# Spreading a shared network's matmul tiles differently around a router's threshold search

## The chip, the cores and the metric

The kernel runs on one core of one Trainium2 chip. The metric is the device time of one execution in microseconds, the median of several runs; lower is better. Matmuls run on TensorE (PE in the profile; PEld are its weight loads), elementwise work on VectorE (DVE), ScalarE (ACT) and GpSimd (POOL), and SyncE (SP) issues most DMAs. Each engine works through its own instructions in the order in which they are written and waits at semaphores for the others.

## What is computed

A decoder layer on 2048 tokens of 256 features: self-attention, cross-attention to 1601 context rows, and a feed-forward stage, each followed by a layer norm. The change lies where the second ends and the third begins. The third, cut to what matters:

```python
logits = flat_x @ gate_w.T                      # 2048 x 16
scores = softmax(logits).T                      # one row for each of 16 experts
topk_weight, topk_idx = top_k(scores, 256)      # each expert takes its 256 best tokens
xg = flat_x[topk_idx]
h  = gelu(xg @ Wg.T) * (xg @ Wu.T)              # 1024 hidden features
eo = (h @ Wd.T) * topk_weight[..., None]
flat_out = zeros.at[topk_idx].add(eo)
shared = (gelu(x @ Sg.T) * (x @ Su.T)) @ Sd.T   # every token, 512 hidden features
x = layernorm(x + flat_out + shared)
```

## The kernel before

The stages run one after the other on every engine: projections, self-attention, cross-attention, the last output rows of cross-attention (`cross_output`), and `route_and_experts`.

**The router.** `cross_output` ends with transposes of the normalised rows (`turn_x2`, L1487), two row tiles at a time. Then TensorE makes the logits (L1908) and transposes them (L1914); VectorE and ScalarE make the softmax; TensorE transposes the probabilities (L1919). The 256th largest probability of each expert is found by bisection on the bits of a float, 30 steps (`BITS`). In a step VectorE compares all probabilities with a candidate and counts (L2114), TensorE adds the counts of the partitions that belong to one expert (a matmul of one column, L1926), and VectorE keeps or drops the bit and sets the next (L2116, L2118). Then come scans on VectorE that number the chosen tokens (L2131 to L2144), a transpose (L1938), one-hot tables (L2154), 32 list matmuls (L1944) and eight that put the token numbers in place (L1951). GpSimd gathers the token rows of experts 0 and 1 by these numbers (L1745, L1752).

**The shared network.** It is cut into 16 gate-up tiles (512 tokens by 128 hidden features) and 16 down tiles (128 tokens). A gate-up tile is four TensorE *pieces* of 512 columns (two for gate, two for up, L1837); ScalarE then takes the gelu and copies the up half (L2009, L2010), and GpSimd multiplies the two (L1780). A down tile is four *parts* of 256 columns (L1846); ScalarE copies it out (L2015) and GpSimd adds it to the rows (L1784). The order of the tiles is `shared_order()`: six gate-up tiles, then down and gate-up tiles in turns, at the end the last down tiles. Gate-up tiles use two pairs of PSUM banks in turns, so tile 2 may begin only when ScalarE has taken tile 0 (`s_gu_taken`).

**What sets the order.** TensorE has nothing of its own to do while VectorE routes, so pieces and parts are put between its routing matmuls by hand: `shared_beside(pe, quarters)` issues the next ones of the order until a budget is used up, where a piece counts two quarters and a part one. The budgets stand at each call; whatever is left after the routing follows in one run (`shared_beside(pe, 1000)`), then the transposes of expert 0's rows, the last two down tiles, and the experts.

```python
while quarters > 0:
    piece = next(left, None)
    if piece is None:
        return
    shared_piece(pe, *piece)
    quarters -= 2 if piece[0] == "gate_up" else 1
```

**The experts' weights.** Gate, up and down of an expert are loaded raw (1 MB each) and split into a high and a low half, in twelve portions of 512 columns: ScalarE writes the high half (L1973), VectorE subtracts (L2047). Expert 0's are loaded by SyncE ahead of the router. ScalarE splits a portion after each of the last twelve shared tiles (`FIRST_SPLITS`); VectorE makes the low halves after the token numbers, five portions, then expert 0's rows, then seven. SyncE loads expert 1's weights only after it has stored the rows that GpSimd's last addition completes. GpSimd goes through the shared tiles in the same order, and after down tile 6 (`GATHER_AFTER`) waits for the token numbers and gathers.

Of the kernel before, what the change touches and what calls it, by code (L numbers as in the profile page):

```python
# [42 lines left out]
QT = BLK // P  # L43
# [1402 lines left out]
def cross_output(nc, s):  # L1446

    with ExitStack() as ctx:
# [3 lines left out]
        def sem(name):  # L1452
            return s.semaphores.enter_context(nc.semaphore(name))
# [13 lines left out]
        z_ready = sem("co_z")  # L1467
# [13 lines left out]
        def turn_x2(pe, n):  # L1481
            pe.wait_ge(s.x2_made, 2 * n + 2)
            if n >= len(banks):
                pe.wait_ge(x2T_taken, n - len(banks) + 1)
            for k in range(KD):
                for j in range(2):
                    mm = pe.transpose(banks[n % len(banks)][:, 2 * k + j, :], s.act[:, 2 * n + j, k * P:(k + 1) * P], s.ident[:, :])  # L1487
            mm.then_inc(x2T_ready, 1)
# [3 lines left out]
        def on_tensor(pe):  # L1492
            for i in range(QT):
                for k in range(KD):
                    mm = pe.transpose(turned[i // 2][:, i % 2, k, :], s.ctx[:, EARLY_OUT + i, k * P:(k + 1) * P], s.ident[:, :])
                if i % 2:
                    mm.then_inc(turned_ready, 1)
            turn_x2(pe, 3)
            for i in range(QT):
                pe.wait_ge(turned_taken, i // 2 + 1)  # L1500
                if i >= 2:
                    pe.wait_ge(z_ready, i - 1)
                for k in range(KD):
                    mm = pe.matmul(y[i % 2][:, 0:D], turned_sb[:, i, k, :], s.w_out[:, k, :], start=(k == 0), stop=(k == KD - 1))
                mm.then_inc(y_ready, 1)
            for n in range(4, EARLY_OUT // 2):
                turn_x2(pe, n)
            pe.wait_ge(s.r_loaded, 64)
            pe.wait_ge(x2T_taken, QT // 2)
            s.shared_beside(pe, 8)  # L1510
            for n in range(EARLY_OUT // 2, NT // 2):
                turn_x2(pe, n)

# [41 lines left out]
def shared_order():  # L1555

    tiles = [("gate_up", u) for u in range(6)]
    for v in range(NT):
        tiles.append(("down", v))
        if 6 + v < NB * ST:  # L1560
            tiles.append(("gate_up", 6 + v))
    return tiles


def route_and_experts(nc, s):

    with ExitStack() as ctx:
# [13 lines left out]
        W_ALL = W_PIECES * len(WEIGHTS)  # L1581
# [14 lines left out]
        SHARED = shared_order()  # L1596
        GATHER_AFTER = SHARED.index(("down", 6))
        ROWS_AFTER = SHARED.index(("down", NT - 3))
        FIRST_SPLITS = len(SHARED) - W_ALL
        assert HALF * E == P and R * R == CAP and R * HALF == P  # L1600
        with ExitStack() as early:
            def sb_early(name, shape, dt=F32):
# [115 lines left out]
        def split_pieces(e, p, first, last, split):  # L1718

            for n in range(first, last):  # L1720
                name, c = WEIGHTS[n // W_PIECES], slice(n % W_PIECES * PIECE, (n % W_PIECES + 1) * PIECE)
                split(name, W_ALL * e + n, s.w_raw[name][:, c], w_parts_at[p][name][:, 0, c], w_parts_at[p][name][:, 1, c])
# [130 lines left out]
        def shared_beside(pe, quarters):  # L1853
# [6 lines that stand above are left out]
# [3 lines left out]
        def on_tensor(pe):  # L1863
# [57 lines left out]
            mm.then_inc(probsT_ready, 1)  # L1921
            pe.wait_ge(same_made, 1)
            for nth in range(BITS):
                shared_beside(pe, 2)
                pe.wait_ge(compared, nth + 1)
                pe.matmul(count_ps, same[:, :], count[:, :], start=True, stop=True).then_inc(counted, 1)  # L1926
            shared_beside(pe, 2)
# [39 lines left out]
        def on_scalar(act):  # L1967
            def split_rows(e, p):
                act.wait_ge(xT_ready, e + 1)
                act.copy(xgT[:, p, 0, :, :], x_ps[:, :, :]).then_inc(x_high, 1)  # L1970
# [33 lines left out]
            def shared_tile(kind, at):  # L2004
                if kind == "gate_up":
                    act.wait_ge(s_gu_ready, at + 1)
                    if at >= 2:
                        act.wait_ge(s_h_ready, at - 1)
                    act.activation(s_gelu[:, at % 2, :], g_ps[at % 2], ACT.Gelu)  # L2009
                    act.copy(s_up[:, at % 2, :], u_ps[at % 2]).then_inc(s_gu_taken, 1)  # L2010
                else:
                    act.wait_ge(s_y_ready, at + 1)
                    if at >= QT:
                        act.wait_ge(acc_ready, at - QT + 1)
                    act.copy(s_down[:, at % QT, :], y_ps[at % 2]).then_inc(s_y_taken, 1)  # L2015
# [3 lines left out]
            for k, (kind, at) in enumerate(SHARED):  # L2019
                shared_tile(kind, at)  # L2020
                n = k - FIRST_SPLITS
                if n >= 0:
                    if n % W_PIECES == 0:
                        act.wait_ge(s.w_loaded[WEIGHTS[n // W_PIECES]], 16)
                    split_pieces(0, 0, n, n + 1, split)
                if k == ROWS_AFTER:
                    split_rows(0, 0)
# [311 lines left out]
```

## Time and profile before

| | |
|---|---|
| median of 3 runs | 1331.45 us (1329.27 to 1331.63) |
| the profiled execution, its time | 1334.15 us |
| its span | 1332.2 us |
| TensorE busy in the span | 1254.7 us, 94% |
| VectorE, ScalarE, GpSimd busy | 77%, 65%, 21% |
| mean granted TensorE clock | 0.969 |

Cross-attention ends at about 893 us, the search runs from 912 to 952, the list matmuls begin at 969, the shared tiles end at about 1011, and the experts take the rest. The page has a line for each engine; the timeline lists instructions, or runs of like instructions, with the idle time of the engine ahead of them and what ended it in brackets. The granted clock is a share of 2.4 GHz.

### The profile page before, as it was taken

How to read it: one execution, taken by the hardware profiler on the slowest of the kernel's cores; microseconds unless marked ns; L12 is line 12 of the kernel's file. 1: busy time of each engine (PE TensorE's matmuls, PEld its weight loads, DVE VectorE, ACT ScalarE, POOL GpSimd, SP SyncE). 2: the span in 40 equal slices, each digit the busy share in tenths (PEclk: the TensorE clock that was granted, in tenths of full speed). 3: DMA queues.
4: the chain of work that ended last, by engine and by line, in shares of the span. 5: the costliest groups of instructions: out<-in, count | busy, mean ns of one | idle time of the engine just before them, and what ended most of it. 6: DMA issues, size and time to landing. Idle time of an engine off the chain costs nothing.

```text
span 1332.2 us, 25793 instructions
## 1 busy us (share of the span) xinstructions
PE 1254.7 (94%) x9870; PEld 835.1 (63%) x9870; DVE 1031.6 (77%) x1697; ACT 868.1 (65%) x1665; POOL 281.1 (21%) x430
## 2 busy tenths in 40 slices
PE   6999999988999999999999999998898999999990
PEld 4889889963444444444444444452458999999990
DVE  4578777866899999999999998346834888888863
ACT  3566767722688888888888888652225666666750
POOL 0025354523001100000000000013242333333323
PEclk8999999989799999999999999999998999999995
DMA  7920020063043300000000000122014666766634
GB/s 244 228 29 1 1 57 1 1 85 103 14 55 49 49 2 2 2 2 1 2 2 2 1 2 2 49 88 75 16 33 158 199 209 217 220 209 194 196 84 134
DMA packets 40657, 100.71 MB, mean 76 GB/s; under 512 B 7672, under 2 KB 23860, under 8 KB 34292
## 3 DMA queue, kind: packets, MB, share of 16 engines
q1 hardware_dynamic: 33900, 88.10, 22.1%
q0 software_dynamic: 6144, 8.65, 3.7%
q10 hardware_dynamic: 520, 2.67, 1.6%
q8 instruction: 64, 1.05, 0.3%
q14 instruction: 29, 0.24, 0.1%
HBM read 81.03 MB, written 18.12 MB: 74 GB/s over the span
## 4 chain that ended last, share of the span: by engine, by line
PE 88%; DVE 6%; ACT 3%; DMA 1%; POOL 1%; issue 1%; SPq 0%; DVEq 0%; POOLq 0%; ACTq 0%
PE o_ps L1256 17%; PE gu_ps L89 14%; PE e_ps L1271 11%; PE a_ps L1194 10%; PE d_ps L89 7%; PE scores L89 6%; PE y L89 6%; PE gu_ps L1837 3%; PE turned L670 2%; PE d_ps L1846 2%; PE pj L89 1%; PE e_ps L1168 1%; ACT xprobs L1350 1%; DVE chunk_max L1362 1%; PE pj L257 1%; PE a_ps L1217 1%
## 5 line engine op out<-in xcount | busy, mean ns | idle before, releaser
L1362 DVE TENSOR_REDUCE chunk_max<-a_ps 128x2 f32<-128x800 f32 (+1 forms) x512 | 481.1, 988 | 55.0 <-PE a_ps L1194 48.4
L1350 ACT ACTIVATE xprobs<-e_ps 128x512 f32<-128x512 f32 (+1 forms) x832 | 451.0, 596 | 101.3 <-PE e_ps L1271 95.4
L1256 PE MATMUL o_ps<-xprobs,cv 128*32 128x256 f32 (+1 forms) x3328 | 267.3, 393 | 4.7 <-ACT xout_sb L1338 3.9
L1194 PE MATMUL a_ps<-k_stack,q_stack 50*128 50x400 f32 (+1 forms) x768 | 155.9, 392 | 0.0
L1271 PE MATMUL e_ps<-q_stack,k_stack 52*128 52x512 f32 (+1 forms) x624 | 145.9, 449 | 0.0
L1256 PEld LDWEIGHTS o_ps<-xprobs,cv 128*32 128x32 f32 (+1 forms) x3328 | 65.7, 108 | 124.3 <-issue 69.9
L1194 PEld LDWEIGHTS a_ps<-k_stack,q_stack 50*128 50x128 f32 x768 | 73.2, 184 | 73.5 <-issue 39.5
L89 PE MATMUL gu_ps<-xgT,w_parts_gate 128*128 128x256 f32 x768 | 114.9, 286 | 4.3 <-DVE e_product L2069 3.4
L89 PE MATMUL gu_ps<-xgT,w_parts_up 128*128 128x256 f32 x768 | 114.2, 285 | 0.0
L1271 PEld LDWEIGHTS e_ps<-q_stack,k_stack 52*128 52x128 f32 (+1 forms) x624 | 68.1, 180 | 60.6 <-ACT xprobs L1350 45.0
L89 PEld LDWEIGHTS gu_ps<-xgT,w_parts_gate 128*128 128x128 f32 x768 | 103.0, 195 | 4.9 <-DVE e_product L2069 3.6
L1134 POOL CAST max_part<-neg_max 128x16 fp32r<-128x16 f32 x16 | 3.1, 196 | 483.1 <-DVE neg_max L1370 483.1
L1993 ACT ACTIVATE e_gelu<-gu_ps 128x256 f32<-128x256 f32 x128 | 49.1, 384 | 85.5 <-PE gu_ps L89 85.3
L89 PEld LDWEIGHTS gu_ps<-xgT,w_parts_up 128*128 128x128 f32 x768 | 102.6, 194 | 0.0
L89 PE MATMUL y<-v,probsT 128*128 128x256 f32 x768 | 100.6, 284 | 0.4 <-DVE probsT L851 0.2
L89 PE MATMUL d_ps<-w_parts_down,e_hidden 128*128 128x256 f32 x768 | 95.9, 284 | 0.0
L89 PE MATMUL scores<-kT,q_tile 128*128 128x512 f32 x384 | 95.1, 396 | 0.0
L89 PEld LDWEIGHTS y<-v,probsT 128*128 128x128 f32 x768 | 92.6, 189 | 0.8 <-DVE probsT L851 0.8
L89 PEld LDWEIGHTS d_ps<-w_parts_down,e_hidden 128*128 128x128 f32 x768 | 93.1, 192 | 0.0
L89 PEld LDWEIGHTS scores<-kT,q_tile 128*128 128x128 f32 x384 | 70.3, 190 | 13.4
L2069 DVE TENSOR_TENSOR e_product<-e_gelu,gu_ps 128x256 f32<-128x256 f32 x128 | 53.7, 420 | 31.9 <-ACT e_gelu L1993 31.8
L2047 DVE TENSOR_TENSOR w_parts_gate<-w_raw_gate,w_parts_gate 128x512 fp32r<-128x512 f32 x64 | 46.5, 728 | 28.4 <-ACT w_parts_gate L1973 25.5
(262 smaller groups left out, 1811.7 us busy)
## 6 DMA issues: line engine op xcount, KB each, us to landing
w_raw_gate<-in_wg SPq DMA_DIRECT2D x16, 1024.0 KB, 5.2
w_raw_up<-in_wu SPq DMA_DIRECT2D x16, 1024.0 KB, 4.7
w_raw_down<-in_wd SPq DMA_DIRECT2D x16, 1024.0 KB, 4.9
q_stack<-q_parts SPq DMA_DIRECT2D x18, 256.0 KB, 9.7
k_parts<-cv SPq DMA_DIRECT2D x2, 1602.0 KB
q_parts<-q_part SPq DMA_DIRECT2D x6, 512.0 KB, 3.4
k_stack<-k_parts SPq DMA_DIRECT2D x6, 400.5 KB
k_stack<-k_parts ACTq DMA_DIRECT2D x6, 400.5 KB
```

What stands on the lines that cost most here:

```text
L89: mm = pe.matmul(out, stationary[a], moving[b], start=(start and n == 0), stop=(stop and n == 2))
L670: mm = pe.transpose(turned[g % 2][:, j, :], probs[:, c * P:(c + 1) * P], s.ident[:, :])
L1194: mm = pe.matmul(a_ps[place["chunk", c] % 2][:, BLK * ab:BLK * ab + b - a], queries(s, n, p)[rows, qt * P:(qt + 1) * P], s.k_stack[p // 4] ...
L1256: mm = pe.matmul(o_ps[VW * h:VW * (h + 1), at], s.cv[0:rows, j, G * g + h, :], probs[0:rows, (it * STEPS + j) % 2, h, at], start=(j == 0 a ...
L1271: pe.matmul(e_ps[at % 3][0:keys, :], s.k_stack[p // 4][rows, p % 4, j * P:j * P + keys], queries(s, n, p)[rows, :], start=True, stop=True) ...
L1350: act.activation(probs[0:rows, (it * STEPS + j) % 2, h, :], e_ps[at % 3][0:rows, :], ACT.Exp).then_inc(exp_done, 1)
L1362: dve.tensor_reduce(chunk_max[:, it % 2, 2 * pair:2 * pair + 2, qt, quarter], a_ps[at % 2][:, :].rearrange("p (a n) -> p a n", a=2)[:, :, ...
L1837: mm = pe.matmul((g_ps, u_ps)[a][at % 2], (s.sg_sb, s.su_sb)[a][:, k, i * P:(i + 1) * P], s.actT[:, k, n * BLK:(n + 1) * BLK], start=(k == ...
L1846: mm = pe.matmul(y_ps[at % 2], s_hidden[:, n % 2, part, q * P:(q + 1) * P], s.sd_sb[:, part, :], start=(part == 0), stop=(part == ST - 1))
L1993: act.activation(gelu[:, i % 2, :], gu_ps[i % 4][:, 0, :], ACT.Gelu).then_inc(g_taken, 1)
L2047: dve.tensor_tensor(low, raw, high.bitcast(F32), ALU.subtract).then_inc(w_low, 1)
L2069: dve.tensor_tensor(product[:, i % 2, :], gelu[:, i % 2, :], gu_ps[i % 4][:, 1, :], ALU.mult).then_inc(h_ready, 1)
```

## The change

Three edits. Ahead of the last two `turn_x2`, TensorE is given a budget of 4 quarters more, behind a wait for VectorE's last output rows (`z_ready`). In the search, every second step's budget is 3 quarters instead of 2. And ScalarE begins to split expert 0's weights twelve tiles earlier, after the ninth shared tile instead of the twenty-first.

```diff
@@ cross_output, on_tensor
             s.shared_beside(pe, 8)
+            pe.wait_ge(z_ready, QT)
+            s.shared_beside(pe, 4)
             for n in range(EARLY_OUT // 2, NT // 2):
                 turn_x2(pe, n)
@@ route_and_experts
-        FIRST_SPLITS = len(SHARED) - W_ALL
+        FIRST_SPLITS = len(SHARED) - 2 * W_ALL
@@ on_tensor
             for nth in range(BITS):
-                shared_beside(pe, 2)
+                shared_beside(pe, 2 + nth % 2)
                 pe.wait_ge(compared, nth + 1)
@@ on_scalar
                 n = k - FIRST_SPLITS
-                if n >= 0:
+                if 0 <= n < W_ALL:
```

A budget of 3 is used up by two pieces, by a piece and a part, or by three parts; when one quarter is left and the next is a piece, the piece is still issued. Since the pieces come from one running order, an added budget moves all later pieces forward too.

TensorE's order around the router, before (`gu_ps0` and `gu_ps2` hold the gate and up half of tiles 0 and 2, `gu_ps1` and `gu_ps3` of tile 1; L1908 are the logits, L1914 their transposes, L1919 the transposes of the probabilities, L1926 a count):

```order
L1837 MATMUL gu_ps0<-activationsT,s_gate 128x512 x2
L1837 MATMUL gu_ps2<-activationsT,s_up_w 128x512 x2
L1487 MATMUL x2T0<-ident,activations 128x128 x4
L1487 MATMUL x2T1<-ident,activations 128x128 x4
L1908 MATMUL small_ps<-activationsT,gate 32x512 x8
L1837 MATMUL gu_ps1<-activationsT,s_gate 128x512
L1914 MATMUL xg_ps<-ident,gate_logitT 128x128 x4
L1837 MATMUL gu_ps1<-activationsT,s_gate 128x512
L1837 MATMUL gu_ps3<-activationsT,s_up_w 128x512 x2
L1919 MATMUL small_ps<-ident,gate_probs 128x128 x2
L1837 MATMUL gu_ps0<-activationsT,s_gate 128x512
L1926 MATMUL small_ps<-gate_count,gate_same 128x1
```

And now (the lines of `route_and_experts` have moved by two):

```order
L1839 MATMUL gu_ps0<-activationsT,s_gate 128x512 x2
L1839 MATMUL gu_ps2<-activationsT,s_up_w 128x512 x2
L1839 MATMUL gu_ps1<-activationsT,s_gate 128x512 x2
L1487 MATMUL x2T0<-ident,activations 128x128 x4
L1487 MATMUL x2T1<-ident,activations 128x128 x4
L1910 MATMUL small_ps<-activationsT,gate 32x512 x8
L1839 MATMUL gu_ps3<-activationsT,s_up_w 128x512
L1916 MATMUL xg_ps<-ident,gate_logitT 128x128 x4
L1839 MATMUL gu_ps3<-activationsT,s_up_w 128x512
L1839 MATMUL gu_ps0<-activationsT,s_gate 128x512 x2
L1921 MATMUL small_ps<-ident,gate_probs 128x128 x2
L1839 MATMUL gu_ps2<-activationsT,s_up_w 128x512
```

Two pieces of tile 1 now stand ahead of the last row transposes, and the first two pieces of tile 2, which stood behind the transposes of the probabilities, now stand ahead of them.

TensorE's order in a stretch of the search, before: one piece or two parts between two counts.

```order
L1926 MATMUL small_ps<-gate_count,gate_same 128x1
L1837 MATMUL gu_ps3<-activationsT,s_up_w 128x512
L1926 MATMUL small_ps<-gate_count,gate_same 128x1
L1846 MATMUL d_ps0<-s_down_w,gate_s_hidden 128x256 x2
L1926 MATMUL small_ps<-gate_count,gate_same 128x1
L1846 MATMUL d_ps0<-s_down_w,gate_s_hidden 128x256 x2
L1926 MATMUL small_ps<-gate_count,gate_same 128x1
```

Now, three of the four steps of a pattern that repeats from step 12 to the end of the search:

```order
L1928 MATMUL small_ps<-gate_count,gate_same 128x1
L1839 MATMUL gu_ps2<-activationsT,s_up_w 128x512 x2
L1928 MATMUL small_ps<-gate_count,gate_same 128x1
L1848 MATMUL d_ps1<-s_down_w,gate_s_hidden 128x256 x2
L1928 MATMUL small_ps<-gate_count,gate_same 128x1
L1848 MATMUL d_ps1<-s_down_w,gate_s_hidden 128x256 x2
L1839 MATMUL gu_ps1<-activationsT,s_gate 128x512
L1928 MATMUL small_ps<-gate_count,gate_same 128x1
```

Every second step holds two pieces, or two parts and a piece. Behind the list matmuls, the old order has 21 pieces and 44 parts left (one piece, five times a down tile and a gate-up tile, six down tiles), the new one 11 and 32 (three pieces, two times a down tile and a gate-up tile, six down tiles). TensorE's order from the list matmuls on, before:

```order
L1944 MATMUL xg_ps<-gate_hot 128x128 x32
L1837 MATMUL gu_ps2<-activationsT,s_up_w 128x512
L1951 MATMUL small_ps<-gate_lists,gate_spread 128x32 x8
L1846 MATMUL d_ps1<-s_down_w,gate_s_hidden 128x256 x4
L1837 MATMUL gu_ps1<-activationsT,s_gate 128x512 x2
L1837 MATMUL gu_ps3<-activationsT,s_up_w 128x512 x2
```

And now:

```order
L1946 MATMUL xg_ps<-gate_hot 128x128 x32
L1839 MATMUL gu_ps1<-activationsT,s_gate 128x512
L1953 MATMUL small_ps<-gate_lists,gate_spread 128x32 x8
L1839 MATMUL gu_ps3<-activationsT,s_up_w 128x512 x2
L1848 MATMUL d_ps0<-s_down_w,gate_s_hidden 128x256 x4
```

The list matmuls stand ten pieces and twelve parts later in the shared network's order than before.

## Rows read from the trace of the kernel before

**Rows 1.** The page, busy time of the engines (share of the span, instructions):

```profile
PE 1254.7 (94%) x9870; PEld 835.1 (63%) x9870; DVE 1031.6 (77%) x1697; ACT 868.1 (65%) x1665; POOL 281.1 (21%) x430
```

**Rows 2.** Chain of waits, end of the shared tiles: start, duration, what

```profile
999.93 6.91 PE d_ps L1846 x32
...
1011.21 1.30 POOL activations L1784
...
1013.27 7.48 DMA w_raw_gate<-in_wg
...
1022.51 7.28 PE gu_ps L89 x36
...
1035.98 11.52 PE gu_ps L89 x96
```

**Rows 3.** Timeline of TensorE in the tail: start, duration, instruction (two for a piece)

```profile
991.17 1.88 PE L1837 MATMUL gu_ps<-activationsT,s_gate 128*128 128x512 f32 x4
992.89 1.88 PE L1837 MATMUL gu_ps<-activationsT,s_up_w 128*128 128x512 f32 x4
```

**Rows 4.** Timeline of TensorE around the router; in brackets idle time and releaser

```profile
903.07 1.30 PE L1487 MATMUL x2T<-ident,activations 128*128 128x128 f32 x8 [1.56 <-DVE activations L1541]
...
909.15 1.88 PE L1837 MATMUL gu_ps<-activationsT,s_up_w 128*128 128x512 f32 x4
911.08 0.44 PE L1919 MATMUL small_ps<-ident,gate_probs 128*128 128x128 f32 x2
912.36 1.10 PE L1837 MATMUL gu_ps<-activationsT,s_gate 128*128 128x512 f32 x2 [0.84 <-ACT gate_s_up L2010]
913.29 0.17 PE L1926 MATMUL small_ps<-gate_count,gate_same 128*128 128x1 bf16 x1
```

**Rows 5.** Timeline of TensorE in the search, counts alone

```profile
916.53 0.18 PE L1926 MATMUL small_ps<-gate_count,gate_same 128*128 128x1 bf16 x1
...
917.68 0.18 PE L1926 MATMUL small_ps<-gate_count,gate_same 128*128 128x1 bf16 x1
...
950.15 0.18 PE L1926 MATMUL small_ps<-gate_count,gate_same 128*128 128x1 bf16 x1
...
952.05 0.18 PE L1926 MATMUL small_ps<-gate_count,gate_same 128*128 128x1 bf16 x1 [0.75 <-DVE gate_mask L2114]
```

**Rows 6.** Timeline of GpSimd and VectorE, gate_cand's durations (min/median/max), TensorE's waits

```profile
950.18 1.27 POOL L1780 TENSOR_TENSOR gate_s_hidden<-gate_s_gelu,gate_s_up 128x512 f32<-128x512 f32 x1 [5.32 <-ACT gate_s_up L2010]
...
950.56 0.91 DVE L2118 SCALAR_TENSOR_TENSOR gate_cand<-gate_dropped,gate_cand 128x1 int32<-128x1 int32 x1
...
L2118 DVE SCALAR_TENSOR_TENSOR gate_cand<-gate_dropped,gate_cand x29: 158/159/1107, 913.7 to 950.6; 128x1 int32<-128x1 int32 x29
...
PE small_ps L1926 <- DVE gate_mask L2114: 5.4, 7, 1.0
```

**Rows 7.** Timeline of ScalarE around the router

```profile
909.85 1.28 ACT L2009 ACT_TABLE_LOAD   x1
...
911.63 0.58 ACT L2010 COPY gate_s_up<-gu_ps 128x512 f32<-128x512 f32 x1
```

**Rows 8.** VectorE's scans by tile: durations in ns, min/median/max

```profile
L2131 DVE TENSOR_TENSOR_SCAN gate_seen<-gate_mask x2: 666/679/692, 953.8 to 954.5; 128x256 f32<-128x256 bf16 x2
```

**Rows 9.** TensorE's timeline at the lists; table by stretch (busy times, PEclk, DMA)

```profile
969.38 2.47 PE L1944 MATMUL xg_ps<-gate_hot 128*128 128x128 f16 x32 [1.91 <-DVE gate_hot L2154]
...
970.50:971.00 0.50, 0.50 (x10) 0.50 (x7) 0.00 (x0) 0.00 (x0) 0.00 (x0) 0.65 0.00 0
971.00:974.00 3.00, 3.00 (x19) 1.78 (x18) 0.51 (x2) 0.30 (x1) 0.00 (x0) 0.50 0.00 0
974.00:974.50 0.50, 0.50 (x3) 0.45 (x3) 0.11 (x1) 0.50 (x2) 0.00 (x0) 0.94 0.00 0
```

**Rows 10.** Timeline of GpSimd, from the gather to the next multiplication

```profile
982.37 0.19 POOL L1745 COPY load_numbers<-token 128x2 uint32<-128x2 uint32 x1
...
989.24 1.28 POOL L1780 TENSOR_TENSOR gate_s_hidden<-gate_s_gelu,gate_s_up 128x512 f32<-128x512 f32 x1
```

## The prediction

> **What bounds the kernel now.** Read the page first: TensorE is busy 94% of the span [rows 1], so almost every microsecond that its queue gives back is a microsecond of the kernel, unless another wait takes its place. The change touches only the stretch from 898 to 1023 us. There I read the chain of waits: from 975 us the shared network's matmuls follow each other without a gap; the last one releases GpSimd's last addition, that one SyncE's store and load of expert 1's weights (7.48 us), and these the experts [rows 2]. All of this hangs on when TensorE is through with the shared tiles: if they end earlier by X, the loads, the stall of 3.4 us behind them and all later experts move by X. The prices there: two gate-up pieces take 992.89 - 991.17 = 1.72 us [rows 3], a piece 0.86; sixteen down parts take 6.91 us [rows 2], a part 0.43.
>
> Ahead of that stretch TensorE is not the limit, and the timelines show where it waits. Before the router it idles 1.56 us for the last normalised rows, and 0.84 us in front of tile 2's first piece, for ScalarE's copy of tile 0 [rows 4]. In the search a plain step takes 917.68 - 916.53 = 1.15 us from count to count; a step in which GpSimd multiplies a tile takes 952.05 - 950.15 = 1.90 [rows 5], because VectorE's candidate step lasts 0.91 us in place of 0.16, up to GpSimd's end. TensorE waited for the comparison so 7 times, 5.4 us [rows 6]. A piece and its count alone need 913.29 - 912.36 + 0.04 = 0.97 us [rows 4], so a plain step leaves TensorE only 0.18 us free and a stalled one 0.92.
>
> **The change part by part.** The sum is made at the point where TensorE ends the shared tiles, as a difference to the profiled execution (1334.15 us, span 1332.2); I apply it to the median of the runs, 1331.45, which is 0.2% lower.
>
> 1. Tail, -13.8 us. Behind the list matmuls the old order has 21 gate-up pieces and 44 down parts, the new one 11 and 32. Ten pieces at 0.86 and twelve parts at 0.43 leave: 8.6 + 5.2 = 13.8. This is gapless TensorE time, so it counts in full.
>
> 2. Ahead of the router, +2.3 us. Tile 1's two gate pieces (1.72 us) fill the idle 1.56 us before the transposes: at most 0.2 late, taken as 0. But they move every later piece two places forward. The six quarters between the logits' and the probabilities' transposes were tile 1's last three pieces; now they are tile 1's last one and tile 2's first two. Tile 2 reuses tile 0's banks and waits for ScalarE's copy of tile 0, which ScalarE makes behind the exponential and a table load of 1.28 us, ending at 912.2 [rows 7]. So TensorE would be through at about 909.2 and stand until 912.36, then do two pieces, and the probabilities, ready for the transpose at 911.08 [rows 4], are turned at 912.36 + 1.72 = 914.1. VectorE's first comparison follows, and the first count comes at 912.56 + 3.0 = 915.6 (the comparison that the old one waited with was over at 912.5) in place of 913.29: +2.3. Behind the waiting TensorE stands the whole search; ScalarE and GpSimd go on. What covers it? Nothing: VectorE has no other work.
>
> 3. The search, +5.2 us. Before, its 29 steps took 952.05 - 913.29 = 38.76 us [rows 4, 5]. Now thirteen of them hold two pieces or as much, 0.97 + 0.86 = 1.83 us; two hold a piece and a part, 0.97 + 0.43 = 1.40; fourteen stay at 1.15. Sum 23.8 + 2.8 + 16.1 = 42.7: +3.9. The stalls of VectorE do not add to this as before. Before, GpSimd's multiplication began 950.18 - (950.15 - 1.15) = 1.18 us after the count that follows a tile's last piece; it takes 1.27, and the next count comes 0.60 after its end (952.05 - 950.18 - 1.27 [rows 5, 6]): 3.05 us, in which now a step of 1.15 and one of 1.83 lie anyway, 2.98. Behind two pieces the count follows the last one 0.18 sooner, so such a pair ends 0.07 to 0.25 late; six or seven times, at most: +1.3. Bounds: all stalls hidden, +3.9; none hidden, seven times 0.75 more, +9.1. I take +5.2, near the lower end, because in the new order a two-piece step stands next to five of the seven tile ends.
>
> 4. The route behind the search, +0.7 us. A tile now ends with the search, so GpSimd's multiplication falls on VectorE's scans (0.67 to 0.69 us each [rows 8]); before, none did. No row shows a scan beside GpSimd. Bounds: 0, as for the comparison, never lengthened, and 1.27, a whole multiplication [rows 6]; I take half, about what the candidate step lost. The Trainium skill (SBUF — State Buffer, section "Who interferes with whom") has VectorE instructions with two SBUF inputs contend with a GpSimd instruction that reads SBUF; the scan is one, and by that it loses up to the rest of the multiplication.
>
> 5. The clock, +1.7 us. Part 2 makes TensorE idle some 3.1 us at one place. After an idle 1.91 us at 969.38 the granted clock fell to 0.65, 0.50 and 0.94 of 2.4 GHz (its lower level is 1.2) from 970.5 to 974.5 [rows 9]: 0.35 + 3.0 + 0.06 = 3.4 us at half, 1.7 lost. After the longer idle at 1022.5, 36 matmuls took 7.28 us in place of 36 x 0.12 = 4.32 [rows 2]: 3.0 lost. After 1.56 us [rows 4] nothing fell. I take the smaller drop and keep 0 and 3.0 as bounds. The old drop at 970 and the one at 1022 stay, since the idle before them does.
> The Trainium skill (TensorE: Matmul & The Clock Gate, section "HAM oscillation — how this bites in real kernels") warns of idle gaps that bring the half rate back each time; it speaks against the change here, and a change that only adds matmuls in idle time would by it gain the clock instead of losing it.
>
> 6. The splits. ScalarE's twelve copies move from the tail into the search, where it has room; VectorE may then take five halves right behind the lists, but the sixth still stands behind expert 0's rows, and expert 1's load behind GpSimd's last addition. So 0: what ScalarE saves ahead of the rows' split ends in the wait for expert 1's weights.
>
> Sum: -13.8 + 2.3 + 5.2 + 0.7 + 1.7 = -3.9, so 1327.6 us.
>
> **The rivals.**
> *No drop of the clock.* The idle could fall so that the clock holds, as after 1.56 us. -3.9 - 1.7 = -5.6: 1325.9. Against it: every idle of 1.9 us or more that I read was followed by a drop. *The larger drop*, as at 1022: -2.6, 1328.9.
> *The stalls do not hide.* If GpSimd's multiplications hold VectorE in steps with one piece, the search costs +9.1 in place of +5.2, and the gain is gone: 1331.5. For it: more tiles pass through GpSimd in the same search. Much the same comes out if GpSimd falls behind: it now reaches its gather (989.24 - 982.37 = 6.9 us [rows 10]) before the tokens exist, stands there, and then owes four multiplications and three additions, 4 x 1.27 + 3 x 0.7 = 7.2, together 14.1 us, before down tile 12, which TensorE reaches 15.5 us after the tokens (ten pieces and four down tiles, 8.6 + 6.9). The slack of 1.4 decides; 2 us more on GpSimd would cost 0.6.
> *Slower: the clock stays down through the search.* Pieces at 1.2 GHz make every step TensorE's: the gain of 5.6 is eaten after 11.2 us at half, and 17 us would give 1331.45 - 5.6 + 8.5 = 1334.4. For it: many short idles in the search's one-piece steps, and behind 1022.5 the drop outlived a second stretch. Against: the old search, with longer idles, kept the full clock, and at half the steps have no idle left.
> *It does not do what it says.* The splits may be worth nothing, as in 6; this is in the sum already.
>
> **How the numbers follow.** Forecast 0.40; larger drop 0.17; no drop 0.20; stalls or GpSimd's lag 0.16; clock down long 0.07. A measurement can tell 0.2%, 2.7 us, from no change. Faster by more: the forecast, no drop, and a third of the larger drop: 0.65. Slower by more: 0.07. Same: 0.28. The range takes in no drop with most stalls hidden (-13.8 + 2.3 + 3.9 + 0.6 = -7.0, 1324.4) and the stalls that do not hide (1331.5); it leaves out the slow rival and whatever is below: 1324.4 to 1331.6.
>
> **What would show it.** In the new timeline: a wait of TensorE for ScalarE's copy of about 3 us in front of tile 2's first piece and ahead of the probabilities' transposes; the first count near 915.6; odd steps of 1.8 us and even ones of 1.15, the last count near 959.5; behind the lists 27 to 28 us of TensorE in place of 41; GpSimd waiting for the tokens; a granted clock of 0.50 near 913. If the wait before the transposes is short, part 2 is wrong and the gain nearer 8; if two-piece steps take well over 2 us, part 3 is.

## The result, and the profile after

| | before | changed |
|---|---|---|
| median of 5 runs each, side by side | 1329.87 us (1326.93 to 1331.63) | 1323.32 us (1320.37 to 1324.11) |
| ratio, 95% interval | | 0.9940 (0.9924 to 0.9957) |
| the profiled execution, its time and span | 1334.15, 1332.2 us | 1324.11, 1322.0 us |
| its mean granted clock | 0.969 | 0.973 |

The change takes 6.5 us off, where 3.9 were forecast: 1323.3 us in place of 1327.6, faster as said, but below the range. Of the 4.3 us between the two figures, 1.6 come from the base: the forecast stands on a median of 1331.45, beside which the same kernel now has 1329.87. The rest, 2.7 us, lies in the terms.

The engines on the page after (busy time, share of the span, instructions; it answers to [rows 1]), then the chain of waits from the list matmuls on, which answers to [rows 2] (start, duration, what):

```profile
PE 1249.6 (95%) x9870; PEld 832.6 (63%) x9870; DVE 1026.8 (78%) x1697; ACT 868.6 (66%) x1665; POOL 282.6 (21%) x430
```

```profile
977.80 1.96 PE xg_ps L1946 x32
...
993.00 6.91 PE d_ps L1848 x32
...
1004.28 0.94 POOL activations L1786
1005.99 6.37 DMA w_raw_gate<-in_wg
...
1021.66 4.05 PE d_ps L89 x30
```

The chain is the old one, from the shared tiles over GpSimd's last addition and expert 1's load to the experts. Three pieces of it got shorter: the lists' own matmuls, the addition and the load. In TensorE's timelines the row transposes of expert 0, the end of the wait in expert 0 (1022.51 us before [rows 2]) and expert 1's first gate-up matmuls lie so, first in the kernel before, then in the changed one:

```profile
1006.67 0.60 PE L1870 MATMUL xg_ps<-ident,xg 128*128 128x128 f32 x4
...
1035.82 0.88 PE L89 MATMUL gu_ps<-xgT,w_parts_gate 128*128 128x256 f32 x6
```

```profile
999.74 0.60 PE L1872 MATMUL xg_ps<-ident,xg 128*128 128x128 f32 x4
...
1014.11 0.98 PE L89 MATMUL gu_ps<-xgT,w_parts_gate 128*128 128x256 f32 x6 [1.92 <-DVE e_product L2071]
...
1018.53 0.60 PE L1872 MATMUL xg_ps<-ident,xg 128*128 128x128 f32 x4
...
1021.66 4.05 PE L89 MATMUL d_ps<-w_parts_down,e_hidden 128*128 128x256 f32 x30 [0.38 <-DVE e_hidden L2053]
...
1025.54 0.88 PE L89 MATMUL gu_ps<-xgT,w_parts_gate 128*128 128x256 f32 x6
```

The 36 gate-up matmuls behind that wait took 7.28 us before, at the lower clock; now they are through in 1018.53 - 1014.11 = 4.4, and TensorE comes to wait 0.38 us for VectorE instead.

TensorE's timeline around the router, which answers to [rows 4], and the table by stretch (busy times, granted clock third from the end):

```profile
900.26 1.88 PE L1839 MATMUL gu_ps<-activationsT,s_gate 128*128 128x512 f32 x4
901.98 1.30 PE L1487 MATMUL x2T<-ident,activations 128*128 128x128 f32 x8
...
911.17 3.78 PE L1839 MATMUL gu_ps<-activationsT,s_gate 128*128 128x512 f32 x4 [2.95 <-ACT gate_s_up L2012]
914.75 0.64 PE L1921 MATMUL small_ps<-ident,gate_probs 128*128 128x128 f32 x2
...
916.88 0.21 PE L1928 MATMUL small_ps<-gate_count,gate_same 128*128 128x1 bf16 x1
```

```profile
910.00:911.00 1.00, 0.00 (x0) 0.00 (x0) 0.00 (x0) 0.99 (x3) 0.00 (x0) 0.69 0.02 2
911.00:917.00 6.00, 5.83 (x10) 2.39 (x10) 0.92 (x3) 1.10 (x3) 2.49 (x2) 0.50 0.19 22
917.00:918.00 1.00, 1.00 (x4) 0.54 (x3) 0.79 (x4) 0.00 (x0) 0.00 (x0) 0.89 0.00 0
```

The wait of 2.95 us for ScalarE's copy is there, and so is the lower of the clock's two levels (0.50 of 2.4 GHz): it sets in towards the end of the wait and lasts for some 6.8 us.

In the search, the counts around one tile end (answers to [rows 5]), the waits of TensorE from 912 to 965 us (total, times, longest), and the start of the lists (answers to [rows 9]):

```profile
955.03 0.17 PE L1928 MATMUL small_ps<-gate_count,gate_same 128*128 128x1 bf16 x1
...
956.20 0.18 PE L1928 MATMUL small_ps<-gate_count,gate_same 128*128 128x1 bf16 x1
...
958.25 0.18 PE L1928 MATMUL small_ps<-gate_count,gate_same 128*128 128x1 bf16 x1
...
961.24 0.17 PE L1928 MATMUL small_ps<-gate_count,gate_same 128*128 128x1 bf16 x1
```

```profile
PE small_ps L1928 <- DVE gate_mask L2116: 0.2, 1, 0.2
```

```profile
977.80 1.96 PE L1946 MATMUL xg_ps<-gate_hot 128*128 128x128 f16 x32 [0.59 <-DVE gate_hot L2156]
```

A plain step is 956.20 - 955.03 = 1.17 us, the step after it 2.05, with GpSimd's multiplication inside. The old 5.4 us of waits for comparisons [rows 6] are down to 0.2. Ahead of the lists TensorE now stands 0.59 us in place of 1.91, and the 32 list matmuls take 1.96 us in place of 2.47: no drop of the clock there.

By stages, between the starts of the same rows in the two profiled executions (the first shared piece starts at 897.91 us before and at 896.82 after):

| stage | before | after | difference | forecast |
|---|---|---|---|---|
| first shared piece to first count | 15.38 | 20.06 | +4.68 | +2.3, clock +1.7 |
| first to last count | 38.76 | 44.36 | +5.60 | +5.2 |
| last count to lists | 17.33 | 16.56 | -0.77 | +0.7 |
| lists to expert 0's row transposes | 37.29 | 21.94 | -15.35 | -13.8 |
| row transposes to issue of expert 1's load | 6.60 | 6.25 | -0.35 | 0 |
| issue to the end of TensorE's wait in expert 0 | 9.24 | 8.12 | -1.12 | 0 |
| from there to expert 1's gate-up | 13.31 | 11.43 | -1.88 | 0 |

That sums to -9.2 us, more than the medians show, because the profiled execution of before lies near the long end of its runs. How much of a single execution is chance can be read from the runs: they list a span and a mean granted clock each, and the two go together. Among 72 runs of the kernel before, the companions of the experiments below, they go from 1322.9 us at 0.976 to 1333.5 us at 0.969. Span times clock is the time that the execution would take with the clock always up, if all time at half rate held TensorE up; it is an estimate, since a drop that falls on idle time costs nothing. The rest of the span is what the clock took. All kernels of this text (the edits of e1 to e11 stand in the next section), means over their runs (± is the standard error):

| kernel | runs | span | span x clock | lost to the clock |
|---|---|---|---|---|
| before | 72 | 1327.6 | 1292.3 ± 0.1 | 35.4 |
| changed, with e10_again | 17 | 1320.4 | 1283.9 ± 0.3 | 36.5 |
| e1_early | 12 | 1328.5 | 1291.1 ± 0.2 | 37.4 |
| e2_search | 12 | 1321.4 | 1284.6 ± 0.3 | 36.9 |
| e3_splits | 12 | 1328.3 | 1291.6 ± 0.3 | 36.8 |
| e4_no_early | 6 | 1319.6 | 1284.0 ± 0.4 | 35.6 |
| e5_filled | 12 | 1327.3 | 1289.9 ± 0.3 | 37.4 |
| e6_tile0 | 6 | 1316.2 | 1281.1 ± 0.4 | 35.1 |
| e7_gather | 12 | 1328.4 | 1289.1 ± 0.3 | 39.3 |
| e8_place | 6 | 1318.9 | 1283.3 ± 0.5 | 35.6 |
| e9_more | 6 | 1314.9 | 1280.7 ± 0.4 | 34.2 |
| e11_no_splits | 9 | 1321.4 | 1284.3 ± 0.3 | 37.1 |

So the change is worth -8.3 ± 0.3 us with the clock up; the forecast had -5.6. The clock takes 1.1 ± 0.6 of it back (35.4 ± 0.4 against 36.5 ± 0.4), where 1.7 were forecast. That part is not shown to differ from nothing: the runs of before lie on three chips, which lost 34.6, 35.2 and 36.5 us on average, and twelve of the 17 runs of the changed kernel lie on the last of these, where they lost 36.4.

### The profile page after: what moved, and what is told of

Same layout as the page of the kernel before. It is cut to its first block, busy times and chain, and to the rows that moved or that the text cites. A ratio compares the mean times of both kernels' runs of the same rounds, so it can differ in the third digit from the quotient of the medians.

```text
span 1322.0 us, 25792 instructions
## 1 busy us (share of the span) xinstructions
PE 1249.6 (95%) x9870; PEld 832.6 (63%) x9870; DVE 1026.8 (78%) x1697; ACT 868.6 (66%) x1665; POOL 282.6 (21%) x430
## 3 DMA queue, kind: packets, MB, share of 16 engines
q10 hardware_dynamic: 520, 2.67, 1.6%
HBM read 81.03 MB, written 18.12 MB: 75 GB/s over the span
## 4 chain that ended last, share of the span: by engine, by line
PE 88%; DVE 5%; ACT 3%; DMA 1%; issue 1%; POOL 1%; SPq 0%; DVEq 0%; POOLq 0%; ACTq 0%
PE o_ps L1256 18%; PE gu_ps L89 13%; PE e_ps L1271 11%; PE a_ps L1194 10%; PE d_ps L89 7%; PE y L89 7%; PE scores L89 6%; PE gu_ps L1839 4%; PE turned L670 2%; PE d_ps L1848 2%; PE pj L89 1%; ACT xprobs L1350 1%; DVE chunk_max L1362 1%; PE pj L257 1%; PE a_ps L1217 1%
## 5 line engine op out<-in xcount | busy, mean ns | idle before, releaser
L776 ACT CAST probsT<-turned 128x512 fp32r<-128x512 f32 x64 | 38.1, 596 | 37.2 <-PE turned L670 37.2
```

The source lines that it names most:

```text
L776: act.copy(probsT[:, 0, 4 * g:4 * g + 4, :], turned[g % 2][:, :, :]).then_inc(probsT_high, 1)
```

## The experiments

The rival theories: (a) the prediction's steps hold and only sizes are off; (b) the idle ahead of the lists and in expert 0 shrank, and the clock drops behind it went away; (c) VectorE's route got shorter because GpSimd does less beside it; (d) the earlier splits are worth something after all.

**One edit at a time.** `e1_early` is the kernel before with the first edit, `e2_search` with the second, `e3_splits` with the third, `e4_no_early` with the second and third:

```diff
 e1_early
+            pe.wait_ge(z_ready, QT)
+            s.shared_beside(pe, 4)
 e2_search
-                shared_beside(pe, 2)
+                shared_beside(pe, 2 + nth % 2)
 e3_splits
-        FIRST_SPLITS = len(SHARED) - W_ALL
+        FIRST_SPLITS = len(SHARED) - 2 * W_ALL
```

> Only the first edit: two pieces more ahead of the last row transposes, search and splits as before. Behind the list matmuls 20 pieces and 42 parts stand, in place of 21 and 44: -1.7 us. By the prediction's steps (wait of about 3 us for ScalarE's copy of tile 0 ahead of the probabilities' transposes +2.3, clock +1.7, old drops stay): +2.3 us against the kernel before. By the stage as the profile of the changed kernel has it (+4.7 from the first shared piece to the first count): +3.0 us. Rival, the wait is harmless because it lies beside the softmax: -1.7 us.

> Only the second edit: three quarters in every second step of the search. Behind the list matmuls 12 pieces and 32 parts stand, in place of 21 and 44: -9 x 0.86 - 12 x 0.43 = -12.9 us. By the prediction's steps: search +5.2, route +0.7, the two old clock drops stay: -7.0 us. By the rival that forms on the changed kernel's profile (search +5.8, route -0.9, and TensorE's idle ahead of the lists is short enough that the old drop of 1.7 us goes): -9.7 us; if the drop at expert 0 goes as well, another -3.0. The profile tells them apart: granted clock 0.50 behind the start of the lists and of expert 0's second run of gate-up, or not.

> Only the third edit: expert 0's splits on ScalarE from twelve tiles earlier. By the prediction: 0, since expert 0 and expert 1's load hang on GpSimd's last addition. Rival: the splits are what shortened TensorE's idle ahead of expert 0's second run of gate-up (3.39 us before, 1.92 after) and so what took the clock drop there away: -1.5 to -4.5 us.

> The changed kernel without its first edit (search and splits alone). Against the changed kernel one piece more stands behind the lists, +0.86. By the prediction's steps the first edit cost 2.3 + 1.7 ahead of the router: this kernel is 3.1 us faster than the changed one, -7.0 against the kernel before. By the changed kernel's profile, where that stage cost 4.7: 3.8 faster than the changed one, -10.4 against the kernel before. Rival, the wait for ScalarE's copy was harmless and the first edit pays: 0.9 slower than the changed one.

Measured, against the kernel before on the same chip (median 1328.70 us):

| kernel | median | ratio (95%) | first piece to first count | last count to lists | lists to row transposes |
|---|---|---|---|---|---|
| e1_early | 1330.27 | 1.0010 (0.9994 to 1.0026) | 19.01 | 17.20 | 34.19 |
| e2_search | 1322.59 | 0.9955 (0.9936 to 0.9973) | 15.39 | 17.18 | 22.80 |
| e3_splits | 1330.21 | 0.9997 (0.9979 to 1.0016) | 16.96 | 18.12 | 37.30 |
| e4_no_early | 1321.93 | 0.9935 (0.9912 to 0.9959) | 16.85 | 17.19 | 22.80 |

The whole gain is the search's edit. Its -6.1 us fit the prediction's -7.0 better than theory (b)'s -9.7, which lies outside the interval. The first edit alone is no gain (+1.6; "harmless", -1.7, is excluded, +2.3 and +3.0 can't be told apart). The third can't be seen in the times. Three figures of the table hold a clock drop that the one execution had by chance: the 18.12 one at 954 us, the 16.96 and the 16.85 one at 902 and 903 us, ahead of the router. `e4_no_early` was expected to beat the changed kernel by over 3 us, and by mean spans it does so by 0.8 ± 0.7: with the clock up the two are equal (1284.0 and 1283.9). Much of the first edit's wait is paid back: by the piece less in the tail (0.86), and by a route 0.63 shorter (16.56 against 17.19).

**Filling the idle ahead of the lists.** The kernel before with four quarters more there:

```diff
-            shared_beside(pe, 20)
+            shared_beside(pe, 24)
             pe.wait_ge(hot_ready, 1)
```

> The kernel before with four quarters more ahead of the list matmuls, which is one piece and one part: the idle there goes from 1.91 us to about 0.6, as in the changed kernel. Behind the lists 20 pieces and 43 parts stand. Theory (the clock drop behind the lists hangs on that idle): -1.3 for the moved work and -1.4 to -1.7 for the drop, -2.9 us against the kernel before, and the granted clock behind the lists stays at 1.00. Prediction's reading (the drop stays): -1.3 us, and 0.50 is still there.

Its profile did what theory (b) said: the idle is 0.61 us, there is no drop behind it, and lists to row transposes take 34.62 us, 2.67 less than before, 1.29 for the moved work and 1.38 for the clock.

```profile
967.37 1.96 PE L1944 MATMUL xg_ps<-gate_hot 128*128 128x128 f16 x32 [0.61 <-DVE gate_hot L2154]
```

Yet the median is 1329.50 us beside 1328.71 before, ratio 1.0004 (0.9987 to 1.0021). That leaves -1.3 us possible and excludes -2.9. The time lost to the clock did not fall, it rose: 37.4 ± 0.7 in the mean against 35.4 ± 0.4 (34.6 ± 0.7 on the same chip). So (b) falls as an explanation of the time, as far as the drop at the lists goes: a drop removed at one place was not a drop less in the execution. In the profile of before the clock stood at 0.50 for 10.2 us behind 284 us; in this one for 3.4 us behind 272 and again behind 286, with no edit near. Why the drops move is left open. The run also shows how far span times clock can be trusted: it puts this kernel 2.4 ± 0.3 below before, where the profile has 1.29 of moved work, so the estimate can be off by about 1 us beyond its ±.

What the other drop of (b), the one in expert 0, costs can be read from all thirteen profiles. From the end of TensorE's wait there to expert 1's gate-up they need 11.42 or 11.43 us where the clock stays up (five), 12.09 or 12.10 with a drop of 3.4 us (four), and 12.90 to 13.31 with one of 6.8 us (four). So the drop costs 0.7 or 1.5 to 1.9 us there, and not the 3.0 that the prediction read from the 36 matmuls alone. A reason shows in part: in the five without a drop TensorE stands 0.36 to 0.38 us for VectorE in that stretch (0.38 in the row of the changed kernel above), in the others it does not, so some of the drop falls on time in which it would wait anyway.

**The wait for tile 0.** The changed kernel, but ScalarE takes tile 0 while it waits for the softmax, and one exponential on a single column brings the table back before the scores come:

```diff
+            shared_tile(*SHARED[0])
+            act.activation(stat[:, 1, 0:1], s.ident[:, 0:1], ACT.Exp)
             act.wait_ge(shifted, 1)
...
-                shared_tile(kind, at)
+                if k:
+                    shared_tile(kind, at)
```

> The changed kernel, but ScalarE takes tile 0 while it waits for the softmax and then makes one exponential on a single column, so that its table for the exponential is loaded before the scores come; the other tiles follow as before. Theory (the wait for that copy is what the first edit costs, as in part 2 of the prediction, and the clock drop behind it comes from the idle): the wait of 2.95 us is gone, the stage from the first shared piece to the first count takes 14.7 to 15.4 us in place of 20.1, no granted clock of 0.50 near 911: -4.0 to -5.4 us against the changed kernel. Rival: a table load of 1.28 us gets onto the softmax's path: -2.7 to -4.1. Rival: the wait is covered by other work and costs nothing: 0.

Measured: median 1318.34 us, ratio to before 0.9915 (0.9894 to 0.9935), in the mean 4.3 us under the changed kernel, where -4.0 to -5.4 was expected. The stage takes 14.66 us. TensorE's and ScalarE's timelines:

```profile
900.73 1.88 PE L1839 MATMUL gu_ps<-activationsT,s_gate 128*128 128x512 f32 x4
...
908.54 1.88 PE L1839 MATMUL gu_ps<-activationsT,s_gate 128*128 128x512 f32 x4
910.47 0.44 PE L1921 MATMUL small_ps<-ident,gate_probs 128*128 128x128 f32 x2
...
911.95 0.18 PE L1928 MATMUL small_ps<-gate_count,gate_same 128*128 128x1 bf16 x1 [0.18 <-DVE gate_mask L2119]
```

```profile
904.39 1.28 ACT L2011 ACT_TABLE_LOAD   x1
...
906.78 1.28 ACT L2020 ACT_TABLE_LOAD   x1
...
908.80 0.42 ACT L2022 ACTIVATE gate_probs<-gate_probs 128x256 f32<-128x256 f32 x1 [0.52 <-DVE gate_probs L2103]
```

Both table loads ahead of the exponential lie in time in which ScalarE had nothing to do, the exponential still waits for VectorE, and tile 2's pieces run through. The granted clock is 1.00 from 890 to 1040 us. This settles part 2: the wait and the drop behind it are the price of the first edit, and they are avoidable.

**GpSimd beside the one-hot build.** The changed kernel, but GpSimd goes to its gather one down tile earlier:

```diff
-        GATHER_AFTER = SHARED.index(("down", 6))
+        GATHER_AFTER = SHARED.index(("down", 5))
```

> The changed kernel, but GpSimd goes to its gather one down tile earlier and so leaves a multiplication and an addition out of VectorE's one-hot build. Theory (what GpSimd does beside the one-hot build lengthens it; the kernel before had two such pairs there and took 10.05 us, the changed one has one pair and takes 8.28): the build takes 6.8 us; the lists start only 0.6 earlier, because TensorE's own 20 quarters end there; GpSimd owes 2 us more after the gather. Against the changed kernel -0.6 us if TensorE does not come to wait for GpSimd in the tail, up to +1.4 if it does. Rival (the build's length has nothing to do with GpSimd): the build stays at 8.3 us.

The rows of before that theory (c) rests on, VectorE's one-hot build (L2154 and L2158) and GpSimd's work beside it:

```profile
959.33 3.88 DVE L2154 TENSOR_SCALAR gate_hot<-gate_digit 128x256 f16<-128x256 int16 x16
963.24 2.29 DVE L2158 TENSOR_TENSOR gate_hot<-gate_hot,gate_number 128x4096 f16<-128x4096 f16 x1
965.45 3.87 DVE L2154 TENSOR_SCALAR gate_hot<-gate_digit 128x256 f16<-128x256 int16 x16
```

```profile
959.88 1.33 POOL L1780 TENSOR_TENSOR gate_s_hidden<-gate_s_gelu,gate_s_up 128x512 f32<-128x512 f32 x1 [7.38 <-PE d_ps L1846]
961.19 0.71 POOL L1784 TENSOR_TENSOR activations<-activations,gate_s_down 128x256 f32<-128x256 f32 x1
964.36 2.30 POOL L1780 TENSOR_TENSOR gate_s_hidden<-gate_s_gelu,gate_s_up 128x512 f32<-128x512 f32 x1 [2.46 <-ACT gate_s_up L2010]
966.62 0.72 POOL L1784 TENSOR_TENSOR activations<-activations,gate_s_down 128x256 f32<-128x256 f32 x1
```

The same in the changed kernel, with the scans ahead of it (they answer to [rows 8]):

```profile
963.05 1.93 DVE L2133 TENSOR_TENSOR_SCAN gate_seen<-gate_mask 128x256 f32<-128x256 bf16 x2
...
969.50 2.26 DVE L2156 TENSOR_SCALAR gate_hot<-gate_digit 128x256 f16<-128x256 int16 x16
971.80 3.24 DVE L2160 TENSOR_TENSOR gate_hot<-gate_hot,gate_number 128x4096 f16<-128x4096 f16 x1
974.96 2.78 DVE L2156 TENSOR_SCALAR gate_hot<-gate_digit 128x256 f16<-128x256 int16 x16
```

```profile
962.59 1.26 POOL L1782 TENSOR_TENSOR gate_s_hidden<-gate_s_gelu,gate_s_up 128x512 f32<-128x512 f32 x1 [4.02 <-ACT gate_s_up L2012]
...
970.66 2.23 POOL L1782 TENSOR_TENSOR gate_s_hidden<-gate_s_gelu,gate_s_up 128x512 f32<-128x512 f32 x1 [5.07 <-ACT gate_s_up L2012]
972.85 2.77 POOL L1786 TENSOR_TENSOR activations<-activations,gate_s_down 128x256 f32<-128x256 f32 x1
```

And in `e7_gather`, where GpSimd stands at its gather through the whole build:

```profile
968.30 2.25 DVE L2156 TENSOR_SCALAR gate_hot<-gate_digit 128x256 f16<-128x256 int16 x16
970.58 2.29 DVE L2160 TENSOR_TENSOR gate_hot<-gate_hot,gate_number 128x4096 f16<-128x4096 f16 x1
972.79 2.25 DVE L2156 TENSOR_SCALAR gate_hot<-gate_digit 128x256 f16<-128x256 int16 x16
```

Two pairs of a multiplication and an addition beside the build: 10.04 us. One pair: 8.28. None: 6.79. That is (c): each pair costs the build 1.5 to 1.8 us, and the change took one pair away. The search's edit alone does that too: in `e2_search` and `e4_no_early` the build takes 8.3 us. There, however, the multiplication falls on the scans from their start (2.35 us for the two, in place of 1.93), and the route comes to 17.2. But the time of `e7_gather` is 1330.73 us, ratio to before 1.0008 (0.9993 to 1.0023), all gain gone. The expectation, +1.4 at most, missed by a wide margin; TensorE in the tail shows why:

```profile
980.55 1.46 PE L1848 MATMUL d_ps<-s_down_w,gate_s_hidden 128*128 128x256 f32 x6
987.85 1.22 PE L1848 MATMUL d_ps<-s_down_w,gate_s_hidden 128*128 128x256 f32 x2 [5.84 <-POOL gate_s_hidden L1782]
```

The fourth part of the first down tile behind the lists needs the very multiplication that was left out, and GpSimd makes it only after the gather. TensorE stands 5.84 us, and within that time the clock drops, for 6.8 us. So the slack of GpSimd is not what is left at the last tiles, as the prediction reckoned it, but what the first tile behind the lists leaves.

**More of the same.** `e8_place` is `e4_no_early` with `shared_beside(pe, 11)` in place of 7 ahead of the transposes of the places; `e9_more` is `e6_tile0` with 9 there.

> Search and splits without the first edit (the kernel e4_no_early), with four quarters more ahead of the transposes of the places: two pieces go into an idle of 1.88 us there. Theory (behind the lists TensorE's time counts in full, as in part 1 of the prediction): 10 pieces in place of 12 behind the lists, -1.7 us against e4_no_early, about -10 against the kernel before. Rival (moving them moves a GpSimd multiplication onto VectorE's one-hot build or its digits, up to 1.6 us): 0.

> e6_tile0 with two quarters more ahead of the transposes of the places: one piece goes into an idle of 1.22 us there, and 10 pieces in place of 11 stand behind the lists. Theory: -0.86 us for the piece; GpSimd's multiplication then begins ahead of VectorE's one-hot build, which takes about 7.4 us in place of 8.3 as in e8_place, so that the lists start up to 0.7 us sooner: -0.9 to -1.6 us against e6_tile0. Rival (GpSimd has less slack in the tail and TensorE comes to wait for it): 0 or slower.

`e8_place`: median 1320.28 us, ratio to before 0.9934 (0.9912 to 0.9955), in the mean 0.7 ± 0.8 us under `e4_no_early`, where 1.7 was expected; the times, from two chips, tell it neither from 0 nor from 1.7. The profile has the 1.71 (lists to row transposes 21.09 in place of 22.80), but that execution then waits longer for expert 1's weights, which took 6.99 us from issue to landing in place of 6.18. `e9_more`: median 1316.71 us, ratio 0.9902 (0.9877 to 0.9926), in the mean 1.3 ± 0.7 under `e6_tile0`, where 0.9 to 1.6 was expected. But the two ran on different chips, and with the clock up they differ by 0.4 ± 0.6. The profiles have the piece less behind the lists (21.08 us in place of 21.94), while the lists do not start sooner (last count to lists 16.63 and 16.56). It is the fastest kernel here, 13 us under the kernel before and some 5.5 under the changed one.

**The changed kernel again, and without the third edit.** `e11_no_splits` takes FIRST_SPLITS and the condition in ScalarE's loop back to those of before.

> The changed kernel itself once more, beside e6_tile0's successor and e11_no_splits on one chip. Theory: span times mean granted clock, the time that the execution would take without drops, is 8 to 9 us under that of the kernel before, and the time lost to the lower clock is 1 to 2 us more than before; -7 us in the median. By the prediction's steps: -5.6 without drops, 1.7 for the clock, -3.9.

> The changed kernel without its third edit. By the prediction: the same time as the changed kernel. Theory (ScalarE's splits ahead of the rows' split push VectorE's chain, and GpSimd's last two additions beside it take 1.27 us in place of 0.92, as in e1_early, e2_search and e5_filled): from the rows' transposes to the load of expert 1's weights 6.60 us in place of 6.25, and with the later load 0.4 to 1.0 us slower than the changed kernel.

`e10_again`: 1322.20 us, ratio 0.9944 (0.9927 to 0.9961); beside the 20 runs of before on its own chip it is 8.0 ± 0.4 us less with the clock up, as expected, and the time lost to the clock is the same (0.0 ± 1.1), where 1 to 2 us more were expected. `e11_no_splits`: 1323.31 us, ratio 0.9947 (0.9928 to 0.9967). In the times the two are not told apart. In the profiles they are, and with them all thirteen: the five without the third edit (before, e1, e2, e5, e11) need 6.59 to 6.61 us from the row transposes to the issue of expert 1's load, the eight with it 6.23 to 6.25. The chain of waits of `e11_no_splits` at that place, to be laid beside the chain of the changed kernel above:

```profile
1002.43 1.30 POOL activations L1786
1004.49 7.76 DMA w_raw_gate<-in_wg
```

GpSimd's last addition takes 1.3 us without the edit and 0.94 with it. ScalarE's last splits stand ahead of its copy of expert 0's rows; without them the rows come sooner (1.26 us after their transposes start VectorE's part in the changed kernel, 1.61 before), and VectorE's run of subtractions lies 0.35 us earlier against the addition. That this is what shortens it was not tried by itself. From the row transposes to the end of TensorE's wait in expert 0 the eight need 14.2 to 15.0 us, the five 15.2 to 16.1: 1.1 us in the mean. The load is part of it, 6.2 to 7.0 us from issue to landing with the edit and 6.9 to 7.8 without; why it is, no run here tells. So (d) holds, for 0.35 us shown at its place and up to 1.1 in all; by span times clock it is 0.7 ± 0.4 (e3_splits) or 0.4 ± 0.4 (e11_no_splits), and neither is clear of its error.

## Why the prediction was right and where it failed

**Right:** part 1. From the lists to the row transposes 21.94 us are left; before, without the 1.4 of its drop, it was 35.9. That is -14.0 against -13.8. Part 3: +5.6 against +5.2, with the lengths of the steps as said, and the stalls of VectorE hide beside TensorE's second piece, but for 0.2 us at a tile's end (2.05 in place of 1.83), as foretold. Part 2: the wait is where it was foretold and 2.95 us long for the 3.1, and `e6_tile0` shows that nothing else is behind it. Its price was right too. From tile 2's first piece to the first count `e6_tile0`, without a drop, takes 911.95 - 908.54 = 3.41 us, the changed kernel 916.88 - 911.17 = 5.71. So 2.3 of the stage's +4.68 are the clock's and 2.4 the wait's, where 2.3 was forecast. In `e11_no_splits`, whose drop there lasts 3.4 us in place of 6.8, the same stretch takes 4.64, and the drop costs 1.2:

```profile
910.58 3.37 PE L1839 MATMUL gu_ps<-activationsT,s_gate 128*128 128x512 f32 x4 [2.95 <-ACT gate_s_up L2012]
...
915.22 0.18 PE L1928 MATMUL small_ps<-gate_count,gate_same 128*128 128x1 bf16 x1 [0.18 <-DVE gate_mask L2116]
```

**Wrong: part 4**, +0.7 where the route got 0.77 us shorter. The scans were right: 1.93 us for the two in place of 1.27, and with the additions behind them about +1.0. What failed is the view of the route: it asked what GpSimd's new multiplication falls on, and not what the old ones had fallen on. Two pairs had lain beside the one-hot build, and the shift left one there: -1.76. The row was there to be read: the line's shortest instruction takes 0.21 us and its longest 1.29. The Trainium skill (SBUF — State Buffer, section "Who interferes with whom") names not only the two-input rule that the prediction used, but also VectorE's two-port modes, into which it says tensor_scalar can go, as holding or waiting for the pair that GpSimd shares. The build is 32 such instructions and one multiplication with two inputs, and the trace agrees (6.79, 8.28, 10.04 us with none, one and two pairs): in the kernel before it is the tensor_scalar instructions that grew (sixteen take 3.88 in place of 2.25), in the changed one the multiplication (3.24 in place of 2.29) and half of the others (2.78). Whether they ran in such a mode, no row says.

**Wrong: part 6**, 0 where the third edit is worth 0.35 us at its place and up to 1.1 in the profiles; in the times it can't be told from 0. The step that failed is "what ScalarE saves ahead of the rows' split ends in the wait for expert 1's weights": the wait hangs on GpSimd's last addition, and that addition is itself shorter when VectorE's subtractions come sooner.

**Part 5, open in its sum and wrong in its reading.** The clock costs 1.1 ± 0.6 us more than before over all runs and 0.0 ± 1.1 on one and the same chip; 1.7 were forecast. That the drop behind the new wait comes is right, and its price of 1.7 lies between the 1.2 and the 2.3 measured for its two lengths. But "the old drop at 970 and the one at 1022 stay, since the idle before them does" failed: the first idle shrank from 1.91 to 0.59 us with the route, the second from 3.39 to 1.92 with the splits and the load, and neither drop is in the profile after. `e5_filled` shows that this is no gain by itself, in the mean. The Trainium skill (TensorE: Matmul & The Clock Gate, section "HAM oscillation — how this bites in real kernels") describes a kernel in which the wait ahead of each tile brings the half rate back; filling one gap did not lower the sum here.

Put together with the clock up: -14.0 + 2.4 + 5.6 - 0.8 - 1.1 = -7.9, and -8.3 ± 0.3 was estimated over the runs, within the 1 us by which that estimate can be off. Against the forecast's -5.6 the route is 1.5 of the difference, the splits up to 1.1. In the two profiled executions the wait in expert 0 ends 1.5 us sooner in place of 1.1, which makes -8.2 or -8.3, and the clock adds -1.0: 2.3 for the new drop, less 1.4 at the lists and 1.9 in expert 0. That is the -9.2 of the table.

**The rivals.** "The stalls do not hide" did not come; nor did the slow clock through the whole search. The larger drop came in the profiles of the changed kernel and of `e10_again` (6.8 us at half, 2.3 lost for the 3.0 foretold), the smaller in those of `e1_early` and `e11_no_splits`. GpSimd's lag did not cost the changed kernel anything, but `e7_gather` shows how near it stood: one tile more in the gather's way costs 8 us, not the 0.6 that the prediction had for 2 us.

## What to carry to other kernels

When work is shifted in time, look at what it lay beside before as well as at what it will lie beside: a helper engine's instruction that leaves a stretch gives back what it had cost there. Price a wait by who needs the delayed thing first, not by the slack at the end. And where spans of one kernel scatter by 10 us with the mean granted clock, read a change from span times clock over many runs, to about 1 us, and stages from profiles, since one profiled execution carries its own drops.

## What the runs showed of the hardware that was not expected

- A drop of the clock does not follow from the idle ahead of it alone. Behind 1.56 or 1.57 us ahead of the last row transposes the clock stayed up in the profiles of before, e2 and e5 and fell in those of e3, e4 and e8; behind 1.73 to 2.54 us in expert 0 it stayed up in five profiles (1.86, 1.88, 1.92, 2.06, 2.54) and fell in three (1.73, 2.39, 2.41). With the longer idles, 2.73 to 3.66 us there, 2.95 at the router and 5.84 in `e7_gather`, it fell every time, for 3.4 or 6.8 us.
- The lottery of these drops moves one and the same kernel by over 10 us (1322.9 to 1333.5), while span times clock scatters by about 1 (standard deviation 1.1).
- VectorE and GpSimd lengthen each other: beside the one-hot build GpSimd's addition took 2.77 us where it takes 0.73 alone, and VectorE's multiplication over the table 3.24 in place of 2.29.
